# Weighted sums moved between even and odd tiles, and loads and stores begun at other places by other engines

## The diff under test

Tiles and units: GpSimd's share moves from odd tiles (1 to 29) to even ones (2 to 30). The two units of a tile are no longer both added in chunks 2 and 3 of the third tile after it: a running list gives an even tile one unit (chunk 1) and an odd tile three (chunks 0, 1, 2). Heavy pieces (Q, K, V, Wo, U, Y) go to even tiles, light ones to odd tiles, except in the last two groups of jobs. Pieces are computed in chunks 2 and 3 of a tile instead of 0 and 1, ScalarE takes one after the tile's exponential instead of before it, and Y is evicted after chunk 3. The statistics of a block's rows come four tiles earlier.

Transfers: a job's rows have two buffers and a load of their own (`load_rows`), begun at the transpose of the job before. The q and k loads come back in four groups of four at tiles 14, 16, 18 and 20. ScalarE, not SyncE, begins the loads of a block's rows (`xin`), the stores of `h2` and `x1`, and the store of a finished block.

```diff
-SHARED = [tile % 2 == 1 and tile < TILES - 1 for tile in range(TILES)]
+SHARED = [tile % 2 == 0 and tile > 0 for tile in range(TILES)]
-PRE_AT = {6: "h1T", 7: "Q", 8: "K", 9: "V"}
-POST_AT = {4: "Wo", 11: "h2T", 14: "logits", 19: "prefix"}
+PRE_AT = {5: "h1T", 6: "Q", 8: "K", 10: "V"}
+POST_AT = {4: "Wo", 11: "h2T", 13: "logits", 19: "prefix"}
+STATS_AT = {0: 1, **{TILES * (n - 2) + 28: n for n in range(2, BLOCKS)}}
-    def take_tile(t):
-        while not is_free(t):
+    def take_tile(t, kind, spread):
+        while not is_free(t) or (spread and (t % 2 == 1) != (kind in LIGHT)):
             t += 1
...
+def unit_slots():
...
+        chunks = {2: (0, 1), 3: (2, 3)}.get(tile, (1,) if tile % 2 == 0 else (0, 1, 2))
+        for ch in chunks:
+            slots[T, ch] = units[done]
+            done += 1
...
-        xs = [sb("xs", [P, D])[:, :]] + [E[n][:, 2048:2048 + D] for n in range(TAIL_SETS)]
+        xs = [sb(f"xs{n}", [P, D])[:, :] for n in range(2)] + [E[n][:, 2048:2048 + D] for n in range(TAIL_SETS)]
...
-            def move_parts(b):
+            def parts_out(b):
...
+            def parts_in(b, terms):
...
-            def load_up(j):
+            def load_rows(j):
...
-                if prev is not None:
-                    wait_piece(sp, "xT", prev)
-                sp.dma_start(xs[k], sorted_dram[bass.ds(row, P), :]).then_inc(xs_in[k], 16)
+                if k == 0 and j > 1:
+                    wait_piece(sp, "xT", j - 2)
+                elif k and job_before(j) is not None:
+                    wait_piece(sp, "xT", job_before(j))
+                at = pair_of(j)[0]
+                sp.dma_start(xs[at], sorted_dram[bass.ds(row, P), :]).then_inc(xs_in[at], 16)
...
+                    rows_at.setdefault(JOB_AT["xT", j - n] - 1 if n < 2 else JOB_AT["xT", j - 1], []).append(j)
...
-                if t == 7 and i + 2 < BLOCKS:
-                    wait_piece(sp, "h1T", i + 1)
-                    sp.dma_start(xin[:, :, :], x_blocks[i + 2]).then_inc(x_in, 16)
-                if t == 10 and 1 <= i <= BLOCKS:
-                    keep(i - 1)
                 if t == 12 and i + 1 < BLOCKS:
-                    move_parts(i + 1)
+                    parts_out(i + 1)
+                if t in (14, 16, 18, 20) and i + 1 < BLOCKS:
+                    parts_in(i + 1, range(t - 14, t - 12))
...
-                    if T == COMBINE_AT[b] + 9:
-                        sp.wait_ge(normed["out"], b + 1)
-                        sp.dma_start(out_blocks[b], h2k[:, :, :]).then_inc(stored, 16)
...
-                    if T in PIECES and ch < 2:
-                        piece(*PIECES[T], ch)
-                    if 3 <= T < NT + 3:
...
-                        elif ch == 2:
-                            weighted(T - 3, 0)
-                        elif ch == 3:
-                            weighted(T - 3, 1)
-                    if tile == 2 and ch == 3 and 1 <= b <= BLOCKS:
+                    if (T, ch) in UNITS:
+                        of, e = UNITS[T, ch]
+                        if of % TILES == 0 and e == 0 and of > 0:
+                            pe.wait_ge(r_taken, of // TILES)
+                        weighted(of, e)
+                    if T in PIECES and ch >= 2:
+                        piece(*PIECES[T], ch - 2)
+                    if tile == 2 and ch == 1 and 1 <= b <= BLOCKS:
                         add_pool_sum(b - 1)
...
+            def keep(b):
+                act.wait_ge(normed["two"], b + 1)
+                act.dma_start(keep_dram[b, 0], h2[:, :, :]).then_inc(h2_kept, 16)
+                act.wait_ge(x1_shifted, b + 1)
+                act.dma_start(keep_dram[b, 1], x1[:, :, :]).then_inc(x1_kept, 16)
...
-                if T + 1 in PIECES and PIECES[T + 1][0] in BY_ACT:
-                    take(*PIECES[T + 1])
+                if T in PIECES and PIECES[T][0] in BY_ACT:
+                    take(*PIECES[T])
...
+                if t == 5 and i + 2 < BLOCKS:
+
+                    act.dma_start(xin[:, :, :], x_blocks[i + 2]).then_inc(x_in, 16)
+                if t == 10 and 1 <= i <= BLOCKS:
+                    keep(i - 1)
+                for b in range(FIRST_BLOCK[NG - 1]):
+                    if T == COMBINE_AT[b] + 10:
+                        act.wait_ge(normed["out"], b + 1)
+                        act.dma_start(out_blocks[b], h2k[:, :, :]).then_inc(stored, 16)
...
-                    if ch == 1 and T in PIECES and PIECES[T][0] == "Y":
+                    if ch == 3 and T in PIECES and PIECES[T][0] == "Y":
                         take_y(PIECES[T][1])
```

More of the change, by code:

```diff
@@ L57 @@
 ZERO_PARTS = 4
-PRE_AT = {6: "h1T", 7: "Q", 8: "K", 9: "V"}
-POST_AT = {4: "Wo", 11: "h2T", 14: "logits", 19: "prefix"}
+PRE_AT = {5: "h1T", 6: "Q", 8: "K", 10: "V"}
+POST_AT = {4: "Wo", 11: "h2T", 13: "logits", 19: "prefix"}
 PRE_PIECES = ("h1T", "Q", "K", "V")
 LIGHT = ("h1T", "h2T", "logits", "prefix", "xT")
+assert all((t % 2 == 1) == (kind in LIGHT) for at in (PRE_AT, POST_AT) for t, kind in at.items())
 BY_ACT = ("h1T", "Q", "K", "V", "h2T", "xT", "U")
 TABLE_READY = 26
+STATS_AT = {0: 1, **{TILES * (n - 2) + 28: n for n in range(2, BLOCKS)}}
 TAIL_BANKS = 3
@@ L85, in job_tiles @@
         tile = max(tile, TILES * (LAST_BLOCK[g] + 1) + TABLE_READY + 2)
+        spread = g < NG - 2
+        turned = at["xT", jobs[0]] = take_tile(tile, "xT", spread)
+        tile = turned + 1
         for j in jobs:
[L87 to L90, removed]
+            at["U", j] = take_tile(max(tile, turned + 1), "U", spread)
+            tile = at["U", j] + 1
+            if j + 1 in jobs:
+                turned = at["xT", j + 1] = take_tile(tile, "xT", spread)
+                if not spread:
+                    tile = turned + 1
+            at["Y", j] = take_tile(tile, "Y", spread)
+            tile = at["Y", j] + 1
     jobs = range(FIRST_JOB[NG - 1], FIRST_JOB[NG])
@@ L167 @@
 T_END = max(COMBINE_AT[-1] + 13, JOB_AT["Y", NJ - 1] + 2)
+def unit_slots():
+    slots = {}
+    units = [(T, e) for T in range(NT) for e in range(2)]
+    done = 0
+    for T in range(TILES * BLOCKS + 3):
+        b, tile = divmod(T, TILES)
+        if T < 3:
+            continue
+        chunks = {2: (0, 1), 3: (2, 3)}.get(tile, (1,) if tile % 2 == 0 else (0, 1, 2))
+        for ch in chunks:
+            slots[T, ch] = units[done]
+            done += 1
+    assert done == 2 * NT
+    return slots
+UNITS = unit_slots()
 def shares_to(T):
@@ L221, in adaln_layer, with pair_of @@
         bias_s = [sb(f"bias_s{n}", [P, NF + D])[:, :] for n in range(2)] + [E[n][:, 3328:3328 + NF + D] for n in range(TAIL_SETS)]
-        def bias_of(j):
+        def pair_of(j):
             k, turn = job_set(j)
@@ L315, in adaln_layer @@
         x_in, x1_in = sem("x_in"), sem("x1_in")
-        xs_in, w1_in, w2_in, y_stored = ([sem(f"{n}{k}") for k in range(1 + TAIL_SETS)] for n in ("xs_in", "w1_in", "w2_in", "y_stored"))
-        bias_in = [sem(f"bias_in{k}") for k in range(2 + TAIL_SETS)]
+        w1_in, w2_in, y_stored = ([sem(f"{n}{k}") for k in range(1 + TAIL_SETS)] for n in ("w1_in", "w2_in", "y_stored"))
+        xs_in, bias_in = ([sem(f"{n}{k}") for k in range(2 + TAIL_SETS)] for n in ("xs_in", "bias_in"))
         last_kept_in = [sem(f"last_kept_in{n}") for n in range(GROUP_SIZES[NG - 1])]
@@ L420, in move_parts @@
                 sp.dma_start(k_dram.rearrange("s (t g) d r -> (g d) s t r", t=2), kparts[:, :, :, :]).then_inc(k_parts_out, 16)
[L421 to L425, removed]
+            def parts_in(b, terms):
+                if 0 in terms:
+                    if b > 1:
+                        sp.wait_ge(scores_ready, NCHUNK * TILES * (b - 1))
+                    sp.wait_ge(q_parts_out, 16 * (b + 1))
+                    sp.wait_ge(k_parts_out, 16 * (b + 1))
+                for t in terms:
                     strip = slice(DH * t, DH * (t + 1))
-                    for dst, src, part in ((qT, q_dram, qp), (kT, k_dram, kp)):
+                    for dst, src, part in ((qT, q_dram, TERMS[t][0]), (kT, k_dram, TERMS[t][1])):
                         sp.dma_start(dst[b % 2][strip, :].rearrange("d (g r) -> d g r", g=HEADS),
@@ L435, in zero_fill @@
                 sp.dma_start(rows[:, part * n:(part + 1) * n, :], zeros).then_inc(zero_filled, 16)
[L437 to L441, removed]
             def load_kept(b):
@@ L456, in _ @@
             row_reg, expert_reg = {}, {}
-            def load_up(j):
+            def load_rows(j):
                 g = JOB_GROUP[j]
                 k, _ = job_set(j)
-                prev = job_before(j)
                 if j == FIRST_JOB[g]:
@@ L468, in load_up @@
                 row = row_reg[j] = sp.value_load(job_entry(j, 1), min_val=0, max_val=BUFS * BUF_ROWS - P)
-                e = expert_reg[j] = sp.value_load(job_entry(j, 0), min_val=0, max_val=NE - 1)
-                if prev is not None:
-                    wait_piece(sp, "xT", prev)
```

(54 more changed lines are left out.)

## The computation

```python
h = _layernorm(x) * (1 + ca) + sa
# x is (2, 4096, 256); the reshape makes 512 separate blocks of 256 rows x 16 columns
Q = (h @ Wq + bq).reshape(N, 16, 4096, 16) / sqrt(256)
K = (h @ Wk + bk).reshape(N, 16, 4096, 16)
V = (h @ Wv + bv).reshape(N, 16, 4096, 16)
scores = jnp.einsum('neax,nebx->neab', Q, K)
A = jax.nn.softmax(scores, axis=2)            # over a, the query axis
x = x + ga * (jnp.einsum('neab,neax->neax', A, V).reshape(N, L, H) @ Wo + bo)
h = _layernorm(x) * (1 + cb) + sb
logits = h @ Wg + bg                          # the two best of 8 experts
eo = relu(h @ W1[e] + b1[e]) @ W2[e] + b2[e]  # for each row, its two experts
y = sum of eo * softmax(two best logits) + h
x = x + gb * (gamma * _layernorm(y) + beta)
```

## Where the time went without the edit

| what | value |
|---|---|
| time, median of 3 runs | 5778.49 us (5777.81 to 5781.7) |
| the profiled execution | 5775.78 us, its span 5774.0 us |
| busy: TensorE / VectorE / ScalarE / GpSimd | 5047.1 / 5068.6 / 4288.5 / 3549.2 us |
| the same, share of the span | 87 / 88 / 74 / 61% |
| granted TensorE clock, mean | 0.961 of full speed |
| busy in the stretch 2440 to 3160 us: TensorE / VectorE | 653.43 / 657.03 of 720 us |
| eviction of one chunk (L818), mean | 1.218 us, 4096 times |
| chain that ended last | PE 37%, DVE 22%, POOL 15%, issue 13%, DMA 6%, SPq 4%, ACT 3% |

### Its profile

One profiled execution on the slowest core, in us unless ns is written; L12 is line 12 of the kernel. 1 busy time (PEld: TensorE's weight loads), 2 busy tenths in 40 slices (PEclk: granted clock), 3 DMA queues, 4 the chain that ended last, 5 costly groups with the idle time before them and its releaser, 6 DMA issues.

```text
span 5774.0 us, 91809 instructions
## 1 busy us (share of the span) xinstructions
PE 5047.1 (87%) x31496; PEld 1913.2 (33%) x31496; DVE 5068.6 (88%) x10206; ACT 4288.5 (74%) x3386; POOL 3549.2 (61%) x4831
## 2 busy tenths in 40 slices
PE   3888889998899998999899998899889998899954
PEld 1222223442233322333233432343323342233434
DVE  3999999998999999988998989898898899988931
ACT  2888877877777777777777777787777787777831
POOL 1566665656765567555775567665686566765543
PEclk7999999999999999999999999999999999999988
DMA  4343224433344413444324432434334432344236
GB/s 111 93 112 72 32 30 93 91 88 66 77 96 88 102 44 81 104 92 89 54 79 91 106 77 49 95 92 88 73 63 103 90 92 59 81 94 90 84 119 196
DMA packets 500531, 495.98 MB, mean 86 GB/s; under 512 B 38112, under 2 KB 411232, under 8 KB 500064
## 3 DMA queue, kind: packets, MB, share of 16 engines
q1 hardware_dynamic: 487776, 456.54, 35.7%
q0 software_dynamic: 12288, 33.57, 1.8%
HBM read 363.09 MB, written 126.89 MB: 85 GB/s over the span
## 4 chain that ended last, share of the span: by engine, by line
PE 37%; DVE 22%; POOL 15%; issue 13%; DMA 6%; SPq 4%; ACT 3%; POOLq 0%; DVEq 0%; ACTq 0%
DVE E L818 19%; PE R L684 14%; PE S L673 13%; POOL pool_sum L1057 4%; DMA xs<-sorted_dram 4%; PE M L647 3%; PE M L636 2%; SPq L428 2%; ACT E L740 2%; POOL E L1055 2%; PE M L596 2%; POOL rz L1037 2%; POOL yg L1170 1%; POOL x L1096 1%; DMA E<-sorted_dram 1%
## 5 line engine op out<-in xcount | busy, mean ns | idle before, releaser
L818 DVE TENSOR_SCALAR_CACHE_REDUCE E<-S 128x1024 f32<-128x1024 f32 x4096 | 4823.5, 1218 | 448.9 <-PE S L673 432.2
L740 ACT ACTIVATE E<-E,row_min 128x4096 f32<-128x4096 f32 x1024 | 3801.4, 3714 | 626.4 <-DVE row_min L825 626.1
L673 PE MATMUL S<-qT,kT 128*128 128x512 bf16 x8192 | 2416.0, 386 | 274.4 <-DVE E L818 230.8
L684 PE MATMUL R<-E,wsum 128*32 128x512 f32 (+1 forms) x16384 | 2011.3, 565 | 88.6 <-POOL wsum L1041 88.6
L1037 POOL TENSOR_TENSOR rz<-zsum,minus_one 128x1 f32<-128x1 f32 x1024 | 566.3, 553 | 1649.9 <-ACT E L740 1642.9
L673 PEld LDWEIGHTS S<-qT,kT 128*128 128x128 bf16 x8192 | 588.1, 98 | 2243.7 <-DVE E L818 1648.8
L1057 POOL TENSOR_TENSOR pool_sum<-pool_sum,E 128x1024 f32<-128x1024 f32 x448 | 1070.5, 2390 | 37.4
L684 PEld LDWEIGHTS R<-E,wsum 128*32 128x32 f32 x16384 | 328.4, 109 | 989.4 <-issue 801.3
L1055 POOL TENSOR_SCALAR E<-E,rz 128x1024 f32<-128x1024 f32 x448 | 500.8, 1118 | 1.0 <-issue 0.6
L759 ACT ACTIVATE hid<-M,bias_s 128x128 f32<-128x128 f32 x644 | 183.3, 367 | 249.0 <-PE M L636 249.0
L636 PEld LDWEIGHTS M<-xT,w1s 128*128 128x128 f32 x2576 | 337.3, 191 | 47.3 <-ACT hT L746 3.8
(11 more groups left out here) (205 smaller groups left out, 2572.9 us busy)
## 6 DMA issues: line engine op xcount, KB each, us to landing
w1s<-in_L_ffn_W SPq DMA_DIRECT2D x161, 512.0 KB, 3.8
w2s<-in_L_ffn_W SPq DMA_DIRECT2D x161, 512.0 KB, 4.0
sorted_dram<-hid SPq DMA_DIRECT2D x12, 2816.0 KB, 17.9
qT<-q_dram SPq DMA_DIRECT2D x256, 128.0 KB, 9.4
kT<-k_dram SPq DMA_DIRECT2D x256, 128.0 KB, 10.2
E<-in_L_ffn_W SPq DMA_DIRECT2D x46, 512.0 KB, 4.6
bias_s<-bias_dram SPq DMA_DIRECT2D x161, 130.0 KB, 3.6
xs<-sorted_dram SPq DMA_DIRECT2D x161, 128.0 KB, 2.8
```

Of the source, the lines that this page charges most:

```text
L673: last = pe.matmul(S[n % 3][:, h, :], kT[b % 2][:, tile_cols(tile)], qT[b % 2][:, q0:q0 + 512], start=True, stop=True)
L684: last = pe.matmul(R[32 * q:32 * q + 32, h, :], wsum[T % 3][:, DH * (1 - e):DH * (3 - e)], heads[:, q, e, h, :], start=(tile == 0 and e == ...
L740: nc.scalar.activation(E[T % RING][:, :], E[T % RING][:, :], ACT.Exp, bias=row_min[T % 3][:, :], scale=-1.0, accum_out=zsum[T % 3][:, :]). ...
L818: dve.tensor_scalar(E[T % RING][:, ch * CHUNK:(ch + 1) * CHUNK].rearrange("p (h n) -> p h n", h=2), S[n % 3][:, :, :], -1.0, None, ALU.mul ...
```

## Expected

VectorE and TensorE together were taken to bound the long middle, so VectorE's waits for scores count. 5778 - 163 (row waits) - 109 (evened tiles) + 25 (ScalarE's transfers) gave about 5530 us, 5450 to 5640 in 8 of 10 cases.

## On the chip

Change in run time: -3.7%.

The changed kernel takes 5566.63 us (median of 4 runs, 5562.25 to 5571.79) against 5780.09 us for the kernel before in the same set of runs, a ratio of 0.9631 (95% interval 0.9614 to 0.9647): 213 us less. The profiled execution took 5562.25 us, its span 5560.5 us.

A forecast was written before the change was run, and what follows sets the result against it.

The forecast's parts named there:

- the row term: TensorE's 21 waits for a job's rows, 187.8 us, nearly all go; less what score buffers hide, about 163 us gained.
- the tile term: Even placing of units and pieces removes half of VectorE's 217 us of short waits for scores: 109 us gained.
- the 25 us lost to ScalarE: ScalarE now issues four transfers in a block and waits for GpSimd ahead of three: 25 us lost.
- the way to a slower kernel that was named: ScalarE inherits SyncE's waits, 474.6 us for the finished block, mostly delaying exponentials: near 5870 us; slower given 0.05.

## Looking back

### Why the prediction was right in its sum and wrong in its terms

The main cause, outright: in the kernel before, a block's q and k parts came back in one run of 16 loads, and the next job's row load stood behind that run in SyncE's queue. It landed up to 12.3 us after its issue, against 2.8 us in the median, and stopped TensorE. Loading the parts in four groups of four from two tiles later on, and nothing else, takes the kernel from 5777.02 to 5544.85 us (ratio 0.9599, 0.9583 to 0.9615), which is all of the measured gain of 213 us. In the changed kernel a second cure acts beside it, as the row load in question is issued 62 us ahead of the first of these loads; which of the two it needs wasn't tried.

The forecast was 5530 us (5450 to 5640); measured were 5566.63 us. It was a sum of three terms, and each stood off. That the sum came within 37 us is in part luck: the row term was too small by 52 us and more, the tile term too large by 109 us, and the 25 us lost to ScalarE didn't show.

**The row waits, forecast at 163 us.** Right in kind, too small. The term took TensorE's 187.8 us of waiting and gave back 21 x 1.2 us that the score buffers hide. VectorE's own waits at these places come to 175.4 us, and 40.0 us right behind them, 215.4 us. The forecast left out that wake. The four groups alone gave 232 us: VectorE's waits for scores fell by 222.3 us (432.2 to 209.9), and its busy time by 10.3 us (5068.6 to 5058.3), for a reason that no run shows.

The forecast also gave both the second row buffer and the groups a part in it. With the buffer and the earlier row load alone, on the old tiles, the kernel took 5738.25 us, 39 us less: SyncE's queue is in program order, and the load, though begun at tile 13 and no longer at 16, came behind the loads of tile 12. It was issued 2.5 us after the last of the 16 and still took some 11.8 us to land. On the old tiles, then, only the groups are needed. The Trainium skill, "DMA: Bandwidth & Descriptors", section "Queues, rings and completion order", says that on each DMA engine the descriptors (the pieces of a transfer) of one issuing queue are consumed in the order of its ring; the traces fit that, as the row load took up to 12.3 us to land in the kernel before against a median of 2.8 us, and at most 6.7 us with four groups.

**The evened tiles, forecast at 109 us.** This step failed. The short waits of VectorE were to halve; they stayed, 164.2 us before and 165.7 us after. (The forecast halved 217 us, in which the wake of the long waits was counted too.) With the new transfers but the old tiles the kernel took 5546.56 us (0.9600, interval 0.9584 to 0.9616), no slower than with all of the change (0.9631 and 0.9616 in two sets of runs). The evening itself did work: VectorE's waits under half a microsecond were 101.3 us with the four groups alone and are 35.8 us in the changed kernel. But new waits took the gain back: its waits of 1 to 4 us were 17 (46.3 us) and are 51 (106.3 us). GpSimd now adds its share of a tile just ahead of its four scatters of a block, and the next tile's weight comes after both, for units that the new list wants earlier; TensorE's waits for weights rose from 88.6 to 147.6 us. With the scatters and one scaling moved behind that weight the kernel took 5483.56 us against 5561.57 us beside it: 78 us, with 75.7 us fewer in the waits for weights. Even so the new tiles and the moved bursts together are worth some 67 us (0.9484 against 0.9600 of the kernel before), not 109. The forecast counted TensorE's work by tile and didn't ask when the weights would be ready.

The new tiles are not harmless either. Put on the old transfers alone they made 6023.34 us, 246 us slower: the first transpose whose row load stands behind the 16 loads came at tile 17 of a block and comes at tile 15 in the new table, and the waits for rows grew from 187.8 to 428.1 us. With the loads mended the new tiles gave nothing by themselves; with GpSimd's bursts moved too, the kernel was the fastest of all that ran.

**ScalarE's new transfers, counted as 25 us lost.** Nothing was lost that can be measured: the four groups alone took 5544.85 us, and the same with the second row buffer and ScalarE's transfers added 5546.56 us; those two weren't timed apart. In the changed kernel ScalarE's idle time ahead of its exponentials is 954.7 us, spent waiting for row minima, and no wait of it for the finished block shows. (It was 626.1 us before and 579.3 us with the new transfers on the old tiles, so the rise comes with the new tiles.) So the way to a slower kernel that was named, ScalarE inheriting SyncE's 474.6 us, didn't come; presumably those had been waits of a queue that stood there early.

### What to carry to other kernels

A wait for a small transfer can be made by a large run issued ahead of it on the same queue: split or spread that run, or begin the small one early enough to pass it. Three tiles earlier still left it behind the run here (39 us gained), while the split gave 232 us. When work is moved between tiles to even out one engine, look at the deadlines that move with it on the engine that feeds it: TensorE's waits for weights grew by 59 us with the new tiles, and moving four scatters and one scaling of rows by a tile gave 78 us. And a stall of the matmul engine can cost more than its length, as the slow stretch behind it counts too: 187.8 us of stalls were 215.4 us of VectorE's waits.

### What the runs showed of the hardware that was not expected

A row load of 128 KB, 2.8 us to landing in the median, took up to 12.3 us behind 16 loads of 128 KB each on the same queue, with the DMA share at 1.20 to 1.25 at one of these places; behind four of them it took 6.7 us at most. SyncE's issue of one of these 16 transfers itself took 0.45 us in the median for the first twelve of a run and 1.2 us, up to 2.47 us, for the last four in the kernel before.
